# Second layer: half of the shared expert moved from the routing into the expert stage, and the expert programs unrolled

## What was changed

The up, Gelu, down and add steps of the shared expert become four functions. Blocks 0 and 1 stay in the routing, except for their two adds, which VectorE makes at the start of the expert stage. Block 2 has its up products ahead of the first tile, in place of the 18 filler matmuls, and its down products behind the tiles 5, 7, 9 and 11; block 3 has its up products behind the tiles 14, 16, 18 and 20 and its down products behind 25, 27, 29 and 31. VectorE adds them behind the tiles 12 and 32. In the second layer the programs of all engines are written out for all 39 tiles; the first layer keeps its loop.

```diff
--- before.py
+++ after.py
@@ -339,10 +339,11 @@
     choices_ready = m.sem(f"{name}_choices_ready")
     onehot_used = m.sem(f"{name}_onehot_used")
     table_ready = m.sem(f"{name}_table_ready")
-    up_ready = m.sem(f"{name}_shared_up_ready")
-    act_ready = m.sem(f"{name}_shared_act_ready")
-    down_ready = m.sem(f"{name}_shared_down_ready")
-    down_used = m.sem(f"{name}_shared_down_used")
+    if w.shared:
+        w.shared.up_ready = m.sem(f"{name}_shared_up_ready")
+        w.shared.act_ready = m.sem(f"{name}_shared_act_ready")
+        w.shared.down_ready = m.sem(f"{name}_shared_down_ready")
+        w.shared.down_used = m.sem(f"{name}_shared_down_used")
     NE = NT * E
     logits_ps = m.ps[:, 0, 0:NE]
     rank_ps = m.ps[:, 1, 0:NE + E]
@@ -379,41 +380,29 @@
 
 
 
-        def block_steps(b):
-            return [(b, f) for f in range(FC)] + [(b, "down")]
-
-        between = [block_steps(2)[0:2], block_steps(2)[2:4], block_steps(2)[4:], block_steps(3)]
-
         @block.tensor
         def _(pe):
-            def shared_expert(steps):
-                for b, f in steps if w.shared else []:
-                    if f != "down":
-                        n = b * FC + f
-                        if n == 0:
-                            pe.wait_ge(m.shared_loaded, w.shared.loads)
-                        if n >= 2:
-                            pe.wait_ge(act_ready, n - 1)
-                        nc.tensor.matmul(m.ps[:, 3 + n % 2, :], w.shared.up[:, f * P:(f + 1) * P],
-                                         m.xnT[:, b * BANK:(b + 1) * BANK], start=True, stop=True).then_inc(up_ready, 1)
-                        continue
-                    if b >= 3:
-                        pe.wait_ge(down_used, b - 2)
-                    pe.wait_ge(act_ready, (b + 1) * FC)
-                    for c in range(4):
-                        for f in range(FC):
-                            last = nc.tensor.matmul(m.ps[:, 5 + b % 3, c * D:(c + 1) * D],
-                                                    shared_a[:, b % 2, f, c * P:(c + 1) * P],
-                                                    w.shared.down[:, f, :], start=(f == 0), stop=(f == FC - 1))
-                    last.then_inc(down_ready, 1)
-
-            shared_expert(block_steps(0))
+            def shared_expert(b):
+                if not w.shared:
+                    return
+                if b == 0:
+                    pe.wait_ge(m.shared_loaded, w.shared.loads)
+                for f in range(FC):
+                    n = b * FC + f
+                    if n >= 2:
+                        pe.wait_ge(w.shared.act_ready, n - 1)
+                    shared_up(nc, m, w.shared, b, f, 3 + n % 2)
+                pe.wait_ge(w.shared.act_ready, (b + 1) * FC)
+                for c in range(4):
+                    shared_down(nc, m, w.shared, shared_a[:, b], b, c)
+
+            shared_expert(0)
             pe.wait_ge(chosen_ready, 1)
 
             nc.tensor.matmul(rank_ps, m.ones_bf[:], before[:].rearrange("p i e -> p (i e)"), start=True, stop=False)
             nc.tensor.matmul(rank_ps[:, 0:NE], m.before_bf[:], both_bf[:].rearrange("p i e -> p (i e)"),
                              start=False, stop=True).then_inc(rank_ready, 1)
-            shared_expert(block_steps(1))
+            shared_expert(1)
             for c in range(CH):
                 pe.wait_ge(rows_ready, c + 1)
                 pe.wait_ge(tokens_ready, c + 1)
@@ -423,7 +412,6 @@
                                             tile_hot[:, c % 2, j, :, :].rearrange("p a s -> p (a s)"),
                                             start=(c == 0 and j == 0), stop=(c == CH - 1 and j == KI // CH - 1))
                 last.then_inc(onehot_used, 1)
-                shared_expert(between[c])
 
         @block.scalar
         def _(act):
@@ -433,28 +421,17 @@
             else:
                 nc.scalar.activation(small[:, 1, :], small[:, 0, :], ACT.Exp).then_inc(exp_ready, 1)
 
-            def activate(steps):
-                for b, f in steps if w.shared else []:
-                    if f == "down":
-                        continue
-                    n = b * FC + f
-                    act.wait_ge(up_ready, n + 1)
-                    if n == 0:
-                        act.wait_ge(m.shared_loaded, w.shared.loads)
-                    if b >= 2:
-                        act.wait_ge(down_ready, b - 1)
-                    nc.scalar.activation(shared_a[:, b % 2, f, :], m.ps[:, 3 + n % 2, :], ACT.Gelu,
-                                         bias=w.shared.up_b[:, f:f + 1]).then_inc(act_ready, 1)
-
-            activate(block_steps(0))
-            activate(block_steps(1))
+            for n in range(2 * FC if w.shared else 0):
+                act.wait_ge(w.shared.up_ready, n + 1)
+                if n == 0:
+                    act.wait_ge(m.shared_loaded, w.shared.loads)
+                shared_gelu(nc, m, w.shared, shared_a[:, n // FC, n % FC, :], n % FC, 3 + n % 2)
             for c in range(CH):
                 act.wait_ge(hot_ready, c + 1)
                 if c >= 2:
                     act.wait_ge(onehot_used, c - 1)
                 nc.scalar.mul(tile_hot[:, c % 2, :, 1, :], hot[:, c % 2], float(c * KI // CH // NT + 1)
                               ).then_inc(choices_ready, 1)
-                activate(between[c])
 
         @block.gpsimd
         def _(pool):
@@ -593,19 +570,37 @@
                                                 in1=table[:, 2, :], op0=ALU.add, op1=ALU.add))
             link(nc.vector.tensor_copy(m.put[:], table[:, 1, :]))
 
-            if w.shared:
-                for b in range(NT // 4):
-                    tiles = m.x[:, 4 * b:4 * b + 4, :]
-                    out = m.tok2[:, 4 * b:4 * b + 4, :]
-                    dve.wait_ge(down_ready, b + 1)
-                    if b == 0:
-                        dve.wait_ge(m.shared_loaded, w.shared.loads)
-                    nc.vector.tensor_tensor(out, m.ps[:, 5 + b % 3, :].rearrange("p (c d) -> p c d", d=D),
-                                            w.shared.down_b.unsqueeze(1).to_broadcast([P, 4, D]), ALU.add
-                                            ).then_inc(down_used, 1)
-                    dve.wait_ge(down_used, b + 1)
-                    nc.vector.scalar_tensor_tensor(out=tiles, in0=out, scalar=0.1, in1=tiles,
-                                                   op0=ALU.mult, op1=ALU.add)
+
+DOWN_BANKS = (5, 7)
+
+
+def shared_up(nc, m, shared, b, f, bank):
+
+    nc.tensor.matmul(m.ps[:, bank, :], shared.up[:, f * P:(f + 1) * P], m.xnT[:, b * BANK:(b + 1) * BANK],
+                     start=True, stop=True).then_inc(shared.up_ready, 1)
+
+
+def shared_gelu(nc, m, shared, out, f, bank):
+
+    nc.scalar.activation(out, m.ps[:, bank, :], ACT.Gelu, bias=shared.up_b[:, f:f + 1]).then_inc(shared.act_ready, 1)
+
+
+def shared_down(nc, m, shared, a, b, c):
+
+    for f in range(FC):
+        last = nc.tensor.matmul(m.ps[:, DOWN_BANKS[b % 2], c * D:(c + 1) * D], a[:, f, c * P:(c + 1) * P],
+                                shared.down[:, f, :], start=(f == 0), stop=(f == FC - 1))
+    last.then_inc(shared.down_ready, 1)
+
+
+def shared_add(nc, m, dve, shared, b):
+
+    tiles, out = m.x[:, 4 * b:4 * b + 4, :], m.tok2[:, 4 * b:4 * b + 4, :]
+    dve.wait_ge(shared.down_ready, 4 * b + 4)
+    nc.vector.tensor_tensor(out, m.ps[:, DOWN_BANKS[b % 2], :].rearrange("p (c d) -> p c d", d=D),
+                            shared.down_b.unsqueeze(1).to_broadcast([P, 4, D]), ALU.add).then_inc(shared.down_used, 1)
+    dve.wait_ge(shared.down_used, b + 1)
+    nc.vector.scalar_tensor_tensor(out=tiles, in0=out, scalar=0.1, in1=tiles, op0=ALU.mult, op1=ALU.add)
 
 
 def experts(nc, m, name, w, after, out, rotary, attention):
@@ -639,6 +634,9 @@
     ROUNDS = 2
     AHEAD = RING - 1
     LOOPS = (SLOT_TILES - AHEAD - FIRST) // (ROUNDS * RING)
+    DOWNS = {5 + 2 * c: (2, c) for c in range(4)} | {25 + 2 * c: (3, c) for c in range(4)}
+    UPS = {14 + 2 * f: f for f in range(FC)}
+    ADDS = {12: 2, 32: 3}
     with ExitStack() as ctx, nc.Block(no_gpsimd_drain=True) as block:
         def sb(n, shape, dt=F32):
             return ctx.enter_context(nc.sbuf_tensor(f"{name}_{n}", shape, dt))
@@ -653,14 +651,17 @@
         ys = sb("ys", [P, RING, D])
         y_in = [sb(f"y{k}", [P, NT, D]) for k in range(K)]
         xT_ps, y_ps = m.ps[:, 4, 0:P], m.ps[:, 6, 0:D]
+        shared_a = sb("shared_a", [P, 2, FC, BANK]) if w.shared else None
         tables = Rotary(nc, m, ctx) if rotary else None
         a = h2 if gated else act1
 
 
         def steps(engine, step):
             known = {}
-            for j in range(FIRST):
+            for j in range(SLOT_TILES if w.shared else FIRST):
                 step(Step(0, j, RING), known)
+            if w.shared:
+                return
             with engine.Fori(0, LOOPS) as n:
                 known = {}
                 for c in range(ROUNDS * RING):
@@ -717,8 +718,28 @@
```

(39 more changed lines are left out.)

## What the kernel has to compute

```python
def _L1_ffn_ref(x, gate_w, gate_bias, Wu, bu, Wd, bd, sWu, sbu, sWd, sbd):
    B, S, H, E, K = (2, 128, 128, 8, 2)
    ...
    x_flat = x.reshape(-1, h)
    scores = jax.nn.sigmoid(x_flat @ gate_w.T + gate_bias)
    top_scores, top_idx = jax.lax.top_k(scores, K)
    top_scores = top_scores / (top_scores.sum(-1, keepdims=True) + 1e-06)
    w = jnp.zeros((T, E), x.dtype).at[jnp.arange(T)[:, None], top_idx].add(top_scores)
    h1 = jnp.einsum('th,efh->etf', x_flat, Wu) + bu[:, None, :]
    a1 = jax.nn.gelu(h1, approximate=False)
    y = jnp.einsum('etf,ehf->eth', a1, Wd) + bd[:, None, :]
    combined = jnp.einsum('te,eth->th', w, y)
    sh = jax.nn.gelu(x_flat @ sWu.T + sbu, approximate=False)
    shared = (sh @ sWd.T + sbd) * 0.1
    return (combined + shared).reshape(b, s, h)
```

## The kernel as it stood

| | us |
|---|---|
| median of 3 runs | 2159.36 (2155.57 to 2175.7) |
| the profiled execution's own time | 2163.67 |
| its span | 2161.9 |
| PE busy | 1869.8 |
| DVE busy | 1322.5 |
| ACT busy | 1130.7 |
| POOL busy | 557.3 |

### Profiler output for the unedited kernel

One profiled execution on the slowest core, in us unless ns is written; L12 is line 12 of the kernel. 1 busy time (PEld: TensorE's weight loads), 2 busy tenths in 40 slices (PEclk: granted clock), 3 DMA queues, 4 the chain that ended last, 5 costly groups with the idle time before them and its releaser, 6 DMA issues. The chain is left out here.

```text
span 2161.9 us, 43072 instructions
## 1 busy us (share of the span) xinstructions
PE 1869.8 (86%) x12279; PEld 1032.0 (48%) x12280; DVE 1322.5 (61%) x3145; ACT 1130.7 (52%) x2578; POOL 557.3 (26%) x545
## 2 busy tenths in 40 slices
PE   3896599999999999999779769999788629998885
PEld 3795123333233233332369655555567515665674
DVE  7455688888788788886355574443331338884411
ACT  2344137777677677777634523333335525666354
POOL 2563000000000000000056425667237420000375
PEclk6898579999899999999979889999899868999998
DMA  4673200000000000000047400000325321110145
GB/s 89 201 226 113 81 12 12 12 16 20 13 13 12 13 13 13 12 12 1 20 155 227 133 1 1 1 1 1 80 68 156 100 87 52 58 47 21 57 149 139
DMA packets 107475, 131.85 MB, mean 61 GB/s; under 512 B 26251, under 2 KB 65803, under 8 KB 107275
## 3 DMA queue, kind: packets, MB, share of 16 engines
q1 hardware_dynamic: 95179, 107.88, 16.3%
q0 software_dynamic: 9984, 20.47, 3.4%
q10 hardware_dynamic: 2112, 1.05, 0.2%
HBM read 107.09 MB, written 21.76 MB: 60 GB/s over the span
## 5 line engine op out<-in xcount | busy, mean ns | idle before, releaser
L1345 DVE TENSOR_REDUCE full_part_max<-ps 128x1 f32<-128x512 f32 x1024 | 635.6, 683 | 105.1 <-PE ps L1234 103.9
L1324 ACT ACTIVATE full_p<-ps 128x512 f32<-128x512 f32 x1024 | 539.0, 602 | 272.2 <-PE ps L1244 269.5
L1234 PE MATMUL ps<-full_ks,full_qs 72*128 72x512 bf16 x1024 | 405.2, 403 | 26.7 <-DMA full_ks<-ones_bf 26.7
L1244 PE MATMUL ps<-full_qs,full_ks 75*128 75x512 bf16 x1024 | 387.1, 388 | 9.2 <-issue 4.8
L1257 PE MATMUL ps<-full_p,full_vh 128*32 128x512 f32 x2048 | 277.6, 614 | 0.8 <-ACT full_p L1324 0.7
L1244 PEld LDWEIGHTS ps<-full_qs,full_ks 75*128 75x128 bf16 x1024 | 98.3, 99 | 316.6 <-ACT full_p L1324 235.0
L1234 PEld LDWEIGHTS ps<-full_ks,full_qs 72*128 72x128 bf16 x1024 | 101.5, 99 | 189.9 <-DVE full_part_max L1345 92.1
L1205 POOL COPY full_vh<-xn 128x128 f32 (+1 forms) x16 | 4.6, 292 | 682.5 <-PE ps L1257 682.4
L1324 ACT ACTIVATE window_p<-ps 128x384 f32<-128x384 f32 (+1 forms) x256 | 113.2, 482 | 91.7 <-PE ps L1225 89.8
L1742 POOL TENSOR_TENSOR wide_total<-wide_total,wide_p 128x512 f32<-128x512 f32 x112 | 143.1, 1277 | 69.5 <-ACT wide_p L1843 59.6
L1843 ACT ACTIVATE wide_p<-ps 128x512 f32<-128x512 f32 x128 | 76.5, 599 | 156.3 <-PE ps L1765 153.4
(11 more groups left out here) (520 smaller groups left out, 3053.1 us busy)
## 6 DMA issues: line engine op xcount, KB each, us to landing
moe0a_experts_w<-in_L_ffn_W SPq DMA_DIRECT2D x78, 256.0 KB
moe0b_experts_w<-in_L_ffn_W SPq DMA_DIRECT2D x78, 256.0 KB
moe1a_experts_w<-in_L_ffn_WuT SPq DMA_DIRECT2D x39, 256.0 KB
moe1b_experts_w<-in_L_ffn_WuT SPq DMA_DIRECT2D x39, 256.0 KB
full_qs<-parts_scratch SPq DMA_DIRECT2D x48, 96.0 KB
full_ks<-parts_scratch SPq DMA_DIRECT2D x16, 288.0 KB
window_qs<-parts_scratch SPq DMA_DIRECT2D x48, 96.0 KB
window_ks<-parts_scratch SPq DMA_DIRECT2D x16, 288.0 KB
```

Source lines behind the costliest of these rows:

```text
L1234: nc.tensor.matmul(bank, qs[t.s][0:ROWS, qt * P:(qt + 1) * P], ks[t.s][0:ROWS, keys], start=True, stop=True).then_inc(max_ready, 1)
L1244: last = nc.tensor.matmul(bank, ks[t.s][:, kt * P:(kt + 1) * P], qs[t.s][:, queries], start=True, stop=not head.MASKED)
L1324: nc.scalar.activation(p[:, ring, p_cols], exp_bank(t, v)[:, 0:queries.stop - queries.start], ACT.Exp, scale=w.scale).then_inc(exp_ready, 1)
L1345: nc.vector.tensor_reduce(part_max[:, u:u + 1], bank, AX.X, ALU.max).then_inc(max_taken, 1)
```

## Timing with the edit

The edit saved 1.2% of the run time.

The changed kernel takes 2138.56 us (median of 4 runs, 2126.95 to 2139.93), the kernel before 2157.47 us over its 4 runs here (2155.05 to 2175.7). The ratio is 0.9879, with a 95% interval from 0.985 to 0.9909: 1.2% faster. The size of the gain depends on the measure: the medians differ by 18.9 us, the means of the same runs (2161.42 and 2136.00 us) by 25.4 us, and the span of the profiled execution fell from 2161.9 to 2136.7 us, by 25.2 us. The predicted direction is right; the predicted gain, 13 us, is about half of the last two and 0.7 of the first.

The account below looks back on a forecast made before the run. Bounds: VectorE's chain and the barrier behind the routing, then GpSimd's gather-scatter alternation. 13.7 - 1.5 - 5.5 = 6.7 us saved per second-layer MoE block, 13 us in both: 2146 us, range 2133 to 2162.

Parts of the forecast that it names:

- The routing: Second layer's routings: table copy about 5.4 us sooner, 8.3 us of adds gone before the experts; about 13.7 us less each.
- The start of the expert stage: Ahead of the first tile: four up products (3.86 us) and an activation replace filler matmuls, costing about 1.5 us.
- The pieces between the tiles: Expert stage: eight down groups and four up products, 11.5 us of TensorE, partly hidden; 5.5 us a stage taken as cost.
- TensorE's work in it 87.15/101 of that, 2.21 us: 0.35 us is free: Per GpSimd round of 2.57 us in the expert stage: TensorE needs 2.21 us, so 0.35 us can take added work.
- As a scatter waits for its tile, slack is hardly stored: Expert stage: unused TensorE time hardly carries over between tiles, so the pieces' cost was taken as 5.5 us, not 3.
- Unrolling should change nothing: Expert tile loop written out: no effect on time, since GpSimd's stream paces the loop.

## Review

### Why the prediction had the direction right and the gain too small

The change took half of the shared expert's products and all its adds out of the two routings of the second layer (moe1a and moe1b) and put these products and adds at the start of the expert stages and, in twelve pieces, between their tiles. There GpSimd gathers the rows of a tile and scatters the output of an earlier one in turn, 2.57 us a round, while TensorE works on a tile. The main cause of the gain is the routing: from its first step to the first gather it ran 13.4 and 14.6 us shorter, because the shared expert's blocks 2 and 3 no longer stand between the chunks of the index table and ahead of the barrier. The main cause of the miss is the expert stage's payback, 0.3 and 3.1 us where 7 us each were forecast.

- The routing. Forecast: 5.4 us from an earlier table and 8.3 us from what stood behind it, 13.7 us each. Measured: 5.3 and 8.1 us in moe1a, 6.6 and 8.0 us in moe1b. Right in size; the first of the two parts varies, as three kernels with the routing of before took 33.9 to 35.8 us and 29.7 to 31.6 us from the first step to the table. One thing was told too simply: the 8.3 us were put down to the adds. 2.8 of them were a wait for TensorE's last down products. Moving three of the four adds alone brought 1.5 us a routing, since those products end nearly as late; and putting two adds back into the changed kernel cost 2.5 us a routing. Only both moves together give 8 us.
- The start of the expert stage. Forecast: it becomes 1.5 us longer, for four up products and an activation in place of filler matmuls, whose results nothing reads. From the first gather to the first scatter it took 11.9 us before and 11.2 after in moe1a, 10.9 and 12.1 in moe1b: 0.2 us longer on average. This term was too large as well, and the two stages that make up the 0.2 us lie 1.0 us to either side of it.
- The pieces between the tiles. Forecast: 5.5 us a stage. Measured: from the first scatter to the last gather the changed kernel took 1.0 and 1.9 us longer than before, and with nothing between the tiles 1.2 and 0.8 us less than with the pieces. This is the step that failed, in its term "TensorE's work in it 87.15/101 of that, 2.21 us: 0.35 us is free". The busy share of a stage also holds the end of each group of matmuls, which the next group covers where one follows at once. An unhindered tile takes 1.90 us from start to start, so 0.67 us of GpSimd's round of 2.57 are free, nearly double, and a pair of tiles with one piece (a group of down products, 0.89 us) needs 4.69 us and not 5.38. It fits into the 5.13 us of two rounds, where the forecast had it 0.25 us too long. With the pieces behind consecutive tiles a tile with its piece took 2.78 us and not 3.17, and the stage was on average no longer than in the changed kernel.
- "As a scatter waits for its tile, slack is hardly stored", the second half of the 5.5 us, failed too. In the changed kernel, ahead of the stage's last few tiles, an output lies ready 0.3 to 2.1 us before its scatter begins, 1.1 to 1.2 us in the median; 0.3 us is what is left where the scatter has waited for it, so an output can be up to 1.8 us late at no cost. With all four down groups of a block in one lump of 3.57 us a scatter waited 2.25 us beyond its usual gap, and the stages grew by 7.6 and 4.2 us over the kernel without pieces. Slack is stored, but no further than that; small pieces are hidden by it and large ones are not.
- "Unrolling should change nothing". Right: alone it gave a ratio of 0.9997 (0.9972 to 1.0021).

In sum the routings brought 28.0 us for 27.4 forecast, and the expert stages took 3.4 us for 14.0 forecast: 0.4 us for 3.0 at their starts and 3.0 us for 11.0 behind them. With 1.90 us in place of 2.21 the same sum would have left only the start's 1.5 us a stage and something for late gathers, and come out near 24 us.

Why moe1b paid 3.1 us and moe1a 0.3 is settled in part. Of the difference of 2.8 us, 2.0 lie in the start, which became 1.2 us longer in moe1b and 0.8 us shorter in moe1a. Half of that is the four up products of the changed kernel, 6.67 us in moe1b and 5.65 in moe1a; the other half is the kernel before, whose starts differed by 1.0 us the other way. The remaining 0.9 us is less than the spread of the kernels without pieces, whatever else they had: 86.0 to 88.1 us from the first scatter to the last gather.

### What to carry to other kernels

Don't take a pipelined engine's need from its busy share: find a place where nothing holds it up and measure from start to start; here that gave 1.90 us for 2.21 us of busy time, and nearly doubled the slack. Where one engine sets a steady pace, fill another's slack in pieces smaller than the time that its results lie ready (here 0.9 us against 1.1 us in the median), and not in lumps. And where two engines end close together at a barrier, moving either's work alone gains only the small difference; count the second engine's end before the gain is booked.

### What the hardware showed that was not expected

TensorE's four first up products in the changed kernel's expert stage took 5.65 us in moe1a and 6.67 us in moe1b, against 3.86 us for four in the routing before. The busy time by stretches of the changed kernel (stretch, length, busy time of PE, PEld, DVE, ACT and POOL, granted clock, DMA share, GB/s) shows why, with the end of the routing, the four up products, and the tiles behind them:

```profile
2000.00:2006.00 6.00, 1.59 (x24) 1.23 (x24) 4.47 (x10) 0.93 (x2) 3.26 (x2) 0.72 0.00 0
2006.80:2013.60 6.80, 6.67 (x8) 2.50 (x8) 2.68 (x4) 2.11 (x4) 3.88 (x4) 0.55 0.61 143
2014.30:2024.00 9.70, 8.67 (x70) 7.95 (x70) 0.88 (x3) 5.50 (x21) 4.43 (x5) 1.00 0.40 116
```

With the shared blocks gone TensorE is busy for 1.59 us of the routing's last 6, and the granted clock falls; over the up products it is 0.55 of full speed, nearly all of it at the 1.2 GHz level, and behind them it is back at 2.4 GHz. In the kernel before, TensorE was busy for 8.25 of the 10.5 us from 2024.0 to 2034.5, and the clock was 1.00. The Trainium skill, page "TensorE: Matmul & The Clock Gate", section "What's actually happening", describes this gate, with the slow level as the state of an idle array; the trace agrees with its two levels here.

The low clock made the up products 1.8 and 2.8 us longer, and that is not hidden. The first transpose of the stage waits for the up products' last activation (L585), first line, from moe1b of the changed kernel, and not for its gather as in the kernel before, second line:

```profile
2014.29 0.33 PE L687 MATMUL ps<-ident,moe1b_experts_xs 128*128 128x128 f32 x1 [0.78 <-ACT moe1b_experts_shared_a L585]
```

```profile
2038.74 0.33 PE L686 MATMUL ps<-ident,moe1b_experts_xs 128*128 128x128 f32 x1 [0.78 <-DMA moe1b_experts_xs<-xn_scratch,take]
```

Five kernels have these up products, so ten expert stages. There the four took from 5.08 to 6.71 us, and the time from the first gather to the first scatter was 5.44 to 5.51 us more than that in each: 10.5 us with 5.08, 11.2 with 5.65, 12.1 with 6.67. At the 3.86 us of the full clock the first transpose would come 4.0 us after the first gather in both stages, an estimate from these rows; before, its gather had landed 3.2 and 3.9 us after it. So nearly all of the 1.8 and 2.8 us is a price of the start.

The kernel before paid for a low clock too, but in its first tiles: 0.56 from 1604.0 to 1609.0 in moe1a, where the changed kernel had 1.00 over its own first tiles (1589.9 to 1594.9). With the three adds moved alone the clock was 1.00 over moe1b's first tiles (2038.8 to 2046.8), and the start, 10.1 us, was the shortest of all. That fits a start which grew by 0.2 us and not by the 1.5 us forecast; no run holds the clock fixed to show it apart.
